# Capacity experts: the rows of an expert gathered through a one-hot product that inverts the places, with dispatch and shared expert in one block

**Profile.** How to read it: one execution, slowest core, us unless ns; L and a number is a source line. 1 busy time by engine, 2 the same in 40 slices (tenths; PEclk the granted TensorE clock), 3 DMA queues, 4 the chain that set the end, 5 groups by cost and what they waited for, 6 DMA issues and landing times. The chain is left out here.

```text
span 1808.7 us, 21727 instructions
## 1 busy us (share of the span) xinstructions
PE 1396.7 (77%) x7610; PEld 774.7 (43%) x7610; DVE 1039.2 (57%) x2140; ACT 607.8 (34%) x1322; POOL 389.4 (22%) x342
## 2 busy tenths in 40 slices
PE   2368878558929963885579999997699958857998
PEld 1112223245713332464246666667444435644443
DVE  3568868642446865333368898881444446634444
ACT  1534434322213332221147767771222212211221
POOL 3122222334530001635043433430000000110000
PEclk9579989869959985898579999999699978957999
DMA  1511110321123304212111111101000020020000
GB/s 44 107 34 37 18 21 2 135 97 29 36 87 104 98 8 162 80 40 62 54 30 30 25 31 30 27 23 52 11 0 0 0 67 1 1 61 0 1 0 23
DMA packets 55952, 75.43 MB, mean 42 GB/s; under 512 B 15704, under 2 KB 38028, under 8 KB 55083
## 3 DMA queue, kind: packets, MB, share of 16 engines
q1 hardware_dynamic: 47754, 69.02, 13.2%
q0 software_dynamic: 8096, 5.11, 1.2%
HBM read 48.31 MB, written 18.98 MB: 37 GB/s over the span
## 5 line engine op out<-in xcount | busy, mean ns | idle before, releaser
L470 DVE TENSOR_TENSOR su<-sg,pu 128x512 f32<-128x512 f32 x104 | 71.4, 687 | 166.8 <-ACT sg L453 166.8
L453 ACT ACTIVATE sg<-pa 128x512 f32<-128x512 f32 x104 | 62.1, 597 | 222.5 <-PE pg L434 222.5
L1826 ACT ACTIVATE prob<-sc,nmax 128x512 f32<-128x512 f32 (+3 forms) x256 | 131.6, 526 | 13.7 <-DVE nmax L1875 13.7
L2266 ACT ACTIVATE pt<-st 128x512 f32<-128x512 f32 (+1 forms) x192 | 90.3, 522 | 131.4 <-PE st L2177 82.7
L1887 DVE TENSOR_SCALAR prob<-prob,inv 128x512 f32<-128x512 f32 (+3 forms) x256 | 127.6, 551 | 3.4
L196 PE MATMUL tp<-ident,xn 128*128 128x128 f32 x96 | 26.7, 434 | 130.0 <-DVE xn L129 130.0
L1875 DVE TENSOR_REDUCE nmax<-sc 128x2 f32<-128x1024 f32 (+3 forms) x128 | 102.3, 819 | 35.3 <-PE sc L1777 35.0
L752 DVE TENSOR_TENSOR hid<-sg,pu 128x366 f32<-128x366 f32 (+1 forms) x88 | 52.0, 591 | 112.2 <-ACT sg L717 112.2
L423 PE MATMUL po<-hid,Wd 128*128 128x512 f32 x208 | 107.8, 599 | 10.2 <-DVE hid L474 10.1
L1836 ACT ACTIVATE probT<-tp 128x1024 f32<-128x1024 f32 (+1 forms) x96 | 84.7, 882 | 87.5 <-PE tp L1787 87.5
L432 PE MATMUL pa<-xnT,Wg 128*128 (+1 forms) x208 | 109.2, 607 | 4.9 <-PEq L275 4.9
(11 more groups left out here) (336 smaller groups left out, 2778.4 us busy)
## 6 DMA issues: line engine op xcount, KB each, us to landing
vb<-v_rows SPq DMA_DIRECT2D x32, 256.0 KB, 5.2
shifted<-plain SPq DMA_DIRECT2D x128, 64.0 KB
Wg<-in_ff_wg SPq DMA_DIRECT2D x2, 2048.0 KB
Wu<-in_ff_wu SPq DMA_DIRECT2D x2, 2048.0 KB
Wd<-in_ff_wd SPq DMA_DIRECT2D x2, 2048.0 KB
outbox<-zeros SPq DMA_DIRECT2D x8, 512.0 KB, 4.0
back<-outbox SPq DMA_DIRECT2D x8, 512.0 KB, 5.8
qs<-parts_q SPq DMA_DIRECT2D x48, 64.0 KB
```

The lines of the kernel that those rows point to most:

```text
L1826: ins = nc.scalar.activation(prob[:, s % 3, e, at:at + w], sc[:, s % 2, e, at:at + w], ACT.Exp, bias=nmax[:, s % 3, e, i:i + 1], accum_out ...
L2266: nc.scalar.activation(pt[:, p % 2, e, u * T:u * T + w], st[:, n % 3, 0:w], ACT.Exp).then_inc(expd.sem, 1)
```

**Old kernel.**

| what | value |
|---|---|
| time, median of 3 runs | 1814.76 us (1812.01 to 1816.21) |
| the profiled execution's own time | 1810.51 us |
| its span | 1808.7 us |
| granted TensorE clock, mean of the span | 0.866 |
| TensorE matmul busy | 1396.7 us (77%) |
| VectorE busy | 1039.2 us (57%) |
| ScalarE busy | 607.8 us (34%) |
| GpSimd busy | 389.4 us (22%) |
| the 64 indirect transfers into the first buffer, on GpSimd | 62.6 us busy |
| the 42 indirect transfers into the second buffer, on GpSimd | 69.9 us busy |

**Reference program.**

```python
h = _layernorm(x, ln_g, ln_b).reshape(Tn, D)        # Tn = 2048, D = 128
logits = h @ Wr                                     # 7 routed experts
top_vals, top_idx = jax.lax.top_k(logits, TOP_K)    # TOP_K = 2
gates = jax.nn.softmax(top_vals, axis=-1)
idx = top_idx.T.reshape(-1)
gat = gates.T.reshape(-1)
tok = jnp.tile(jnp.arange(Tn), TOP_K)
onehot = jax.nn.one_hot(idx, E_ROUTED, dtype=jnp.int32)
pos = jnp.sum(jnp.cumsum(onehot, axis=0) * onehot, axis=-1) - 1
keep = pos < CAPACITY                               # CAPACITY = 366
pos_c = jnp.where(keep, pos, CAPACITY)
xe = jnp.zeros((E_ROUTED, CAPACITY, D), h.dtype).at[idx, pos_c].set(h[tok], mode='drop')
a = jnp.einsum('ecd,edf->ecf', xe, W1)
b = jnp.einsum('ecd,edf->ecf', xe, W3)
ye = jnp.einsum('ecf,efd->ecd', jax.nn.silu(a) * b, W2)
out_slots = ye[jnp.clip(idx, 0, E_ROUTED - 1), jnp.clip(pos_c, 0, CAPACITY - 1)]
out_slots = out_slots * (gat * keep.astype(gat.dtype))[:, None]
routed = jnp.zeros((Tn, D), h.dtype).at[tok].add(out_slots)
shared = jax.nn.silu(h @ W1s) * (h @ W3s) @ W2s
out = routed + SHARED_SCALE * shared
```

**Patch.** The rows are no longer scattered. The normalised rows are stored once, in the order of the tokens. The places are turned round, from "the place of a token" to "the token of a place": VectorE makes a one-hot of each pair's slot in its tile and a table of each pair's id and gate by tile, and 32 matmuls on TensorE, which sum into one tile of 122 x 42, give the id and the gate of every slot. GpSimd then gathers each expert's rows with three indirect transfers of 122 rows, two experts ahead. Dispatch and experts are one block: TensorE begins the shared expert right after the logits, while VectorE is in the chain that finds the places. The product of the shared expert's two halves moves from VectorE to GpSimd, and for it ScalarE copies the second half out of the accumulator. The first buffer's clearing goes away.

The diff, cut to its core (the chain that finds the places, up to `place`, is the same):

```diff
+def capacity_block(nc, S, X, xn, xnT, Wr, Wg, Wu, Wd, gb, rows_in, outbox, ident, C, loaded, loaded_at, clear_outbox, outbox_zeroed):
...
+            rows = rows_in.rearrange("(p n) d -> p n d", n=NT)
+            for b in range(B):
+                sp.dma_start(rows[:, b * TPB:(b + 1) * TPB, :], xn[:, b * TPB:(b + 1) * TPB, :]).then_inc(put_in.sem, 16)
             clear_outbox(sp)
...
+        @block.gpsimd
+        def _(pool):
+            def multiply(j, f):
+                u = j * FT + f
+                if f == 0 and j >= 2:
+                    pool.wait_ge(down.sem, down.at(j - 1))
+                pool.wait_ge(opened.sem, opened.at(u + 1))
+                nc.gpsimd.tensor_tensor(hid[:, j % 2, f, :], sg[:, u % 2, :], su[:, u % 2, :], ALU.mult).then_inc(shared_hidden.sem, 1)
+            def fetch(e):
+                for c in range(3):
+                    at = 3 * e + c
+                    nc.gpsimd.indirect_dma_start(xs[:, e, c, :], None, rows_in, bass.IndirectOffsetOnAxis(ap=row_in[:, at:at + 1], axis=0),
+                                                 bounds_check=B * T - 1, oob_is_err=False).then_inc(fetched[e].sem, 16)
+            def put(j, e):
+                pool.wait_ge(taken.sem, taken.at(j + 1))
+                for c in range(3):
+                    at = 3 * e + c
+                    nc.gpsimd.indirect_dma_start(outbox, bass.IndirectOffsetOnAxis(ap=row_out[:, at:at + 1], axis=0), ys[:, j % 2, c, :], None,
+                                                 bounds_check=2 * B * T - 1, oob_is_err=False).then_inc(stored[j % 2].sem, 16)
+            for j, (kind, e) in enumerate(jobs):
+                if kind == "shared":
+                    for f in range(FT):
+                        multiply(j, f)
+                        if j == B - 1 and f == 1:
+                            pool.wait_ge(known.sem, known.at(1))
+                            pool.wait_ge(put_in.sem, put_in.at(16 * B))
+                            fetch(0)
+                else:
+                    if e == 0:
+                        fetch(1)
+                        fetch(2)
+                        pool.wait_ge(targets.sem, targets.at(1))
+                        pool.wait_ge(outbox_zeroed, 16 * OUT_PIECES)
+                    elif e + 2 < E:
+                        fetch(e + 2)
+                    put(j, e)
...
             def turn(e):
-                pe.wait_ge(fetched[e].sem, fetched[e].at(16))
+                pe.wait_ge(fetched[e].sem, fetched[e].at(48))
                 if e:
                     pe.wait_ge(entered.sem, entered.at(e))
+                else:
+                    pe.wait_ge(chosen.sem, chosen.at(2))
                 for c in range(3):
-                    ins = nc.tensor.transpose(tp[:, c * SLOTS:(c + 1) * SLOTS], xs[:, e, c, 0:P], ident[0:SLOTS, 0:SLOTS])
+                    ins = nc.tensor.transpose(tp[:, c * SLOTS:(c + 1) * SLOTS], xs[:, e, c, :], ident[0:SLOTS, 0:SLOTS])
                 ins.then_inc(turned.sem, 1)
             def up(j, f):
                 kind, i = jobs[j]
                 u = j * FT + f
-                if u >= 2:
-                    pe.wait_ge(hidden.sem, hidden.at(u - 1))
+                if 2 <= u < SHARED + 2:
+                    pe.wait_ge(opened.sem, opened.at(u - 1))
+                elif u >= 2:
+                    pe.wait_ge(hidden.sem, hidden.at(u - SHARED - 1))
...
             def down_products(j):
                 kind, i = jobs[j]
-                pe.wait_ge(hidden.sem, hidden.at((j + 1) * FT))
+                if kind == "shared":
+                    pe.wait_ge(shared_hidden.sem, shared_hidden.at((j + 1) * FT))
+                else:
+                    pe.wait_ge(hidden.sem, hidden.at((j + 1) * FT - SHARED))
...
+            def count():
+                pe.wait_ge(chosen.sem, chosen.at(1))
+                flat = ob[:, :, :].rearrange("p n e -> p (n e)")
+                nc.tensor.matmul(tp[:, 0:PAIRS_ * 8], C["upto"][:, :], flat, start=True, stop=True)
+                nc.tensor.matmul(tp[:, PAIRS_ * 8:2 * PAIRS_ * 8], C["ones"][:, :], flat, start=True, stop=True).then_inc(counted.sem, 1)
+            def invert(piece):
+                pe.wait_ge(spread.sem, spread.at(piece + 1))
+                for m in range(piece * PIECE, (piece + 1) * PIECE):
+                    ins = nc.tensor.matmul(inverse, slot_of[:, m, :], told[:, m, :], start=(m == 0), stop=(m == PAIRS_ - 1))
+                if piece == 3:
+                    ins.then_inc(inverted.sem, 1)
+            for n in range(NT):
+                ins = nc.tensor.matmul(logits[:, n, 0:E], xnT[:, n * P:(n + 1) * P], Wr[:, :], start=True, stop=True)
+            ins.then_inc(have.sem, 1)
+            pe.wait_ge(loaded, loaded_at)
             for j, (kind, i) in enumerate(jobs):
...
                     up(j, f)
+                    if j == 0 and f == 2:
+                        count()
                     if f == 1 and j >= 1 and not (kind == "expert" and i == 0):
                         down_products(j - 1)
+                    if j == 2 and f == 2:
+                        invert(0)
+                        invert(1)
+                    if j == 2 and f == 3:
+                        invert(2)
+                        invert(3)
...
+                    if 2 <= u < SHARED + 2:
+                        act.wait_ge(shared_hidden.sem, shared_hidden.at(u - 1))
                     nc.scalar.activation(sg[:, u % 2, 0:w], pa[:, u % 2, 0:w], ACT.Silu).then_inc(silu.sem, 1)
+                    if kind == "shared":
+                        act.wait_ge(silu.sem, silu.at(u + 1))
+                        nc.scalar.activation(su[:, u % 2, :], pu[:, u % 2, :], ACT.Copy).then_inc(opened.sem, 1)
+                    if j == 1 and f == 0:
+                        act.wait_ge(expd.sem, expd.at(1))
+                        nc.scalar.activation(ex[:, :], ex[:, :], ACT.Exp).then_inc(expd.sem, 1)
...
+            link(nc.vector.tensor_tensor(steps[:, :, :], bc(place[:, :], TILES + 1), edges, ALU.is_ge))
+            link(nc.vector.tensor_reduce(off[:, :], steps[:, :, 1:TILES + 1], AX.X, ALU.add))
+            nc.vector.tensor_tensor(tile_of[:, :, :], steps[:, :, 0:TILES], steps[:, :, 1:TILES + 1], ALU.subtract)
+            link(nc.vector.scalar_tensor_tensor(off[:, :], off[:, :], -float(SLOTS), place[:, :], ALU.mult, ALU.add))
+            nc.vector.tensor_tensor(told[:, :, 0:TILES], tile_of[:, :, :], bc(C["ids"][:, :], TILES), ALU.mult)
+            dve.wait_ge(expd.sem, expd.at(2))
+            link(nc.vector.tensor_scalar(v1[:, :], ex[:, :], 1.0, None, ALU.add))
+            link(nc.vector.reciprocal(gates[:, 0:NT], v1[:, :]))
+            link(nc.vector.tensor_tensor(gates[:, NT:PAIRS_], ex[:, :], gates[:, 0:NT], ALU.mult))
+            link(nc.vector.tensor_tensor(told[:, :, TILES:2 * TILES], tile_of[:, :, :], bc(gates[:, :], TILES), ALU.mult))
+            for piece in range(4):
+                m = slice(piece * PIECE, (piece + 1) * PIECE)
+                nc.vector.tensor_tensor(slot_of[:, m, :], bc(off[:, m], SLOTS), C["slots"][:, :].unsqueeze(1).broadcast_to([P, PIECE, SLOTS]),
+                                        ALU.is_equal).then_inc(spread.sem, 1)
+            take(0)
+            dve.wait_ge(inverted.sem, inverted.at(1))
+            told_ids = inverse[:, 0:TILES]
+            nc.vector.tensor_scalar(second[:, :], told_ids, B * T + 0.5, -float(B * T), ALU.is_ge, ALU.mult)
+            link(nc.vector.tensor_scalar(first[:, :], told_ids, -0.75, 0.25, ALU.add, ALU.max))
+            link(nc.vector.tensor_tensor(second[:, :], second[:, :], first[:, :], ALU.add))
+            nc.vector.tensor_copy(row_in[:, :], second[:, :]).then_inc(known.sem, 1)
+            link(nc.vector.tensor_scalar(missing[:, :], told_ids, 0.5, ABSENT, ALU.is_lt, ALU.mult))
+            link(nc.vector.tensor_tensor(missing[:, :], missing[:, :], first[:, :], ALU.add))
+            link(nc.vector.tensor_copy(slot_gate[:, :], inverse[:, TILES:2 * TILES]))
+            nc.vector.tensor_copy(row_out[:, :], missing[:, :]).then_inc(targets.sem, 1)
+            for j in range(1, B - 1):
+                take(j)
```

More of the change, by code:

```diff
@@ L23 @@
 FF0_EXPERTS, FF0_DIM = 7, 512
-ROW = P + 2
 ABSENT = 1e6
@@ L490, in experts @@
         s.passed(B)
-def dispatch(nc, S, xnT, Wr, C, row_in, xe):
-    E = FF0_EXPERTS
+def capacity_block(nc, S, X, xn, xnT, Wr, Wg, Wu, Wd, gb, rows_in, outbox, ident, C, loaded, loaded_at, clear_outbox, outbox_zeroed):
+    E, FT, CAP = FF0_EXPERTS, FF0_DIM // P, FF0_CAPACITY
+    SLOTS, TILES, PAIRS_ = CAP // 3, 3 * FF0_EXPERTS, 2 * NT
+    PIECE = PAIRS_ // 4
+    assert SLOTS * 3 == CAP
+    jobs = [("shared", c) for c in range(B)] + [("expert", e) for e in range(E)]
+    SHARED = B * FT
+    width = {"shared": T, "expert": CAP}
     with ExitStack() as ctx:
@@ L502, in dispatch @@
         m1, v1, v2, ex = room.sb("m1", [P, NT]), room.sb("v1", [P, NT]), room.sb("v2", [P, NT]), room.sb("ex", [P, NT])
```

(146 more changed lines are left out.)

21 lines of the change are left out of this document (6 added, 15 removed).

**Forecast.** From the first expert's result on, GpSimd's serial gathers and scatters were to set the pace, the last scatter ending 8 us or more later per layer, 16 in the two, giving 1831 us, range 1804 to 1850.

**Outcome.** New time over old: 1.0117, so slower.

The change makes the kernel slower: 1831.88 us (median of 4 runs, 1829.53 to 1840.59) against 1813.38 us before (4 runs), a ratio of 1.0117 with a 95% interval of 1.0071 to 1.0163. The profiled executions take 1833.74 us (span 1831.9 us, granted TensorE clock 0.873) and 1810.51 us.

The account below looks back on a forecast made before the run.

Parts of the forecast that it names:

- The routing leaves the path: Between logits and shared expert: starting the shared expert right after the logits takes some 13 us off each layer's path.
- landing and reload of the scattered rows: Before the first expert: the last scatter's landing and reload, about 4 us by estimate, also leave the path.
- The inversion costs 7 us: In the shared expert's stretch: 64 passes on TensorE, at 3.73 us per 32, add 7 us.
- A shared product costs 2.1 us on GpSimd: In the shared expert: each product moved to GpSimd takes about 2.1 us, from 1.055 us for half the width.
- where the forecast put 6: In the shared expert: the first expert's gathers sit between the last products on GpSimd, 6 us of waiting.
- The first result comes some 4 us earlier: At the first expert's end: its result is ready only some 4 us earlier, near 451 us instead of 455.
- A gather of 122 rows costs what a scatter of 122 rows costs: GpSimd's transfers: a gather costs 1.66 us like a scatter; with 0.30 us between two, three take 5.9 us.
- the way in which the forecast said that it could fail: GpSimd's transfers: gathers cost 0.98 us, eleven groups 57 us, time about 1806 us; chance of over 0.2% faster 0.22.
- The last scatter ends 65 us after the first one starts: In the experts: seven scatters and four gathers, 11 times 5.9 us, end near 516 us against 508.1 before.
- a late gather for the last expert may add a few: Near the experts' end: a late gather may add a few us to the last scatter's end near 516 us.
- 8 us for each layer: Whole layer: the last scatter ends 8 us or more later, 16 in the two layers, TensorE's waits partly on top.

**Why the prediction was right.**

The forecast was 1831 us, slower, and the kernel takes 1831.88 us. The direction and the mechanism hold; that the sum agrees so closely is luck, since its terms are off by more.

**The main cause.** After the change GpSimd issues both the gathers of the experts' rows and the scatters of their results, one after the other, at about 2.0 us each with the 0.30 us between two. TensorE needs 8.0 us for an expert, and GpSimd needs about 12 us for its three gathers and three scatters. From the first scatter to the last, the first of the two layers takes 72.4 us instead of 50.6. With the gathers alone moved off GpSimd (plain loads of fixed rows, issued by the sync engine before the first scatter), that stretch was 50.4 us again, as before the change, and the kernel took 1787.96 us, some 43 us less than with the gathers. So the early start of the shared expert and the inversion are a gain on balance, and the gathers on GpSimd turn it into a loss.

**The routing leaves the path: right.** The forecast said that 13 us of routing go from the path of each layer. Before, TensorE's first shared matmul came 13.2 us after the logits' end; after, it follows them directly (374.11 us, with the logits ending near 374.3). VectorE does the routing beside it. The 4 us that the forecast put for the landing and reload of the scattered rows are there too: TensorE waited 4.2 us for the first expert's rows before, and not at all after.

**The inversion costs 7 us: right, with a slower TensorE behind it in one layer.** Its matmuls take 3.51 and 3.79 us in the first of the two layers. With 28 of the 32 left out, which saves 6.4 us of matmuls, the first scatter came 9.4 us earlier in that layer and 5.0 in the other. In the first, two shared matmuls right behind the inversion's first half took 1.71 and 1.91 us, where such a one took 1.02 us just before. The granted clock was 1.00 of full speed from 401.4 to 406.4 us and 0.57 from 406.4 to 409.6 us, so for most of these 3.2 us the lower of its two levels, 1.2 and 2.4 GHz; TensorE had been busy without a gap when it fell. With most of the inversion gone such matmuls took 1.02 to 1.10 us there. In the second layer the whole inversion was followed by 1.10 and 1.02 us too, so the inversion alone does not bring the fall, and no run shows what does. The Trainium skill says in "TensorE: Matmul & The Clock Gate", Part 1, that the clock has two levels and follows what TensorE has been doing; the trace agrees on the two levels, and does not show what made it fall here.

**A shared product costs 2.1 us on GpSimd: wrong, and it did not matter.** It was scaled from a product of half the width at 1.055 us. The median is 1.27 us, and GpSimd waited 69.6 us in all for ScalarE's copies in front of the products. What did matter is that the first expert's gathers sit between the products: TensorE waited 4.4 us for the last two, where the forecast put 6.

**The first result comes some 4 us earlier: right in one layer, too small in the other.** Counted from the logits, the first scatter came 3.3 and 9.1 us earlier.

**A gather of 122 rows costs what a scatter of 122 rows costs: right, and it is the number of rows that does it.** The forecast took 1.66 us from the scatters; the gathers take 1.73. With index lists and tiles of 128 rows (and one memset of the list, nothing else changed), a gather took 1.00 us and the kernel 1816.28 us, about 15 us less. This is also the way in which the forecast said that it could fail: with gathers of 0.98 us, eleven groups of transfers would take 57 us, GpSimd would hardly hold the experts back, and the time would be 1806 us. The two figures do not go together: 57 us from a first scatter at 451 us end at 508 us, as before the change, which gives about 1815 us. In the run GpSimd did hold the experts back: three gathers and three scatters still took about 10 us against TensorE's 8.0, and the eleven groups took 64.9 us, some 8 of them waits of GpSimd for results.

**The last scatter ends 65 us after the first one starts: too short.** This is the term that was mis-sized. Eleven groups of three transfers fill 66 us, and the stretch takes 74.1. The other 8 us are waits of GpSimd, most of them one of 6.5 us for the last experts' results. They come from the order: each later gather is issued behind a scatter, so TensorE waited 16.0 us for rows, and its results then came late for GpSimd. TensorE was also slower behind such waits (1.44 us for a matmul that takes 0.78 us otherwise, and 49.79 us of matmuls in the stretch instead of 43.99), which the forecast did not count. The forecast named the late gathers with the words "a late gather for the last expert may add a few". Fetching three experts ahead instead of two, with the same transfers, filled 6 of the 7 us in which GpSimd waited for the first result, and took away the waits behind it: the stretch went from 72.4 to 58.3 us, and the kernel took 1813.42 us, where no difference to the kernel before can be measured. So the slowdown as measured hangs on both, the price of a gather and the place of the gathers in GpSimd's order.

**What the forecast left out.** It counted 8 us for each layer, 16 in the two, which on 1814.76 us before make its 1831. Counted from the logits, the last scatter came 18.5 and 13.1 us later, 31.6 us in the two layers and twice the 16. The scatters' stretch took 44 us more than before instead of about 24, and the start gained 12 us instead of 8. Two things that the forecast does not have took some of it back. The norm ended 4 us earlier in all: before, the sync engine was still issuing the clearing of the scatter buffer when the norm was done (two such transfers, in the first of the two layers, took from 348.07 to 370.03 us, and the logits started at 370.56 us), and that clearing is gone; no run shows this by itself. The rest of the program took 4.3 us less in the profiled run, for which no cause was looked for; the code ahead of the first of the two layers, the same in all kernels, took 346.6 to 358.6 us in the traces. That the total came out within 1 us is therefore luck; that GpSimd's transfers set the pace and make the kernel slower is not.

**What to carry to other kernels.**

An engine that is idle in a stage has room for as much work as fits into that stage's period: GpSimd's three scatters took 5.6 us of the 8.0 of an expert, so 2.4 us were free, and three gathers need 6. Count the transfers of a serial queue against the period of the engine that sets the pace, before moving work onto the queue, and issue the loads that the next step waits for ahead of the stores that nothing waits for soon. It is also worth pricing a transfer by its number of rows in the trace at hand, since here the larger one was the cheaper.

**What the runs showed of the hardware.**

A transfer of 128 rows was cheaper on GpSimd than one of 122: gathers 1.00 against 1.73 us, scatters 0.98 (rows of 520 bytes) against 1.67 us (rows of 512 bytes). Only the gathers were changed by themselves. "DMA: Bandwidth & Descriptors" in the Trainium skill says, under "Why a DMA increments its semaphore by 16 and not by 1", that a transfer is split over the largest number of DMA engines up to 16 that divides its rows, with an exception for some direct copies. By that rule 128 rows would go to 16 engines and 122 to 2, which is an estimate from the page. No row here shows over how many engines a transfer went, or that GpSimd's time depends on it.

VectorE and GpSimd slowed each other where they ran at the same time. In the kernel after, the least, median and most of one instruction in ns, VectorE's one-hot and GpSimd's product:

```profile
L771 DVE TENSOR_TENSOR slot_of<-off,slots x8: 1159/1172/2241, 398.1 to 760.9; 128x976 f32<-128x976 f32 x8
...
L556 POOL TENSOR_TENSOR hid<-sg,su x32: 1258/1269/2051, 379.2 to 781.3; 128x512 f32<-128x512 f32 x32
```

In the first of the two layers they overlap from 398.1 to 401.4 us: two products take 3.69 us instead of 2.5, and four one-hots 6.45 us instead of 4.7. The Trainium skill's "GPSIMD Engine Reference" says under "Key points" that GpSimd shares its interfaces to the on-chip memory with VectorE and contends with VectorE instructions that have two inputs there; the one-hot has two, and the trace agrees.
